# Head-pair scores multiplied over 64 partitions each, with preparatory steps moved at both ends of attention (gated cross-attention and routed experts, one core)

## The chip, the cores and the metric

The kernel runs on one core of one Trainium2 chip. The metric is the device time in microseconds of one execution. Before the change it is 591.8 us, the median of 3 runs (590.98 to 592.68).

## The reference, cut to what matters

Four batches of 512 tokens with 256 features go through 16-head cross-attention (heads of 16 features) against 512 context rows, and then through a layer that sends each token to 2 of 8 experts.

```
q = jnp.einsum('btf,hfd->bhtd', x_to, Wq) + bq[None, :, None, :]
k = jnp.einsum('bsf,hfd->bhsd', x_from, Wk) + bk[None, :, None, :]
v = jnp.einsum('bsf,hfd->bhsd', x_from, Wv) + bv[None, :, None, :]
scores = jnp.einsum('bhtd,bhsd->bhts', q, k) / jnp.sqrt(jnp.float32(DH))
attn = jax.nn.softmax(scores, axis=-1)
out = jnp.einsum('bhts,bhsd->bhtd', attn, v)
...
x = x + jnp.tanh(g_xattn[0]) * _L0_xattn_ref(_layernorm(x, axis=-1), ctx_1024, ...)
x = x + jnp.tanh(g_ffn[0]) * _L0_ffn_ref(_layernorm(x, axis=-1), ...)
```

The second line for `x` is the expert layer: a gate picks two experts per token, each expert is `silu(x w0) * (x w1)` times `wo`, and the two results are added with softmax weights.

## The kernel before, in words

**Heads, groups, slots.** The 16 heads of a batch are 4 groups (g) of 4 heads; a group is 2 pairs of heads. Queries and keys are kept as fp16 high and low parts, stacked by DMA on 64 partitions for each head: head r of a pair owns partitions 64r to 64r+63 (rows of high part, low part, a row for the maximum, padding). `QS[:, pair, :]` holds both heads of a pair. `KS[:, pair, r, :]` holds the keys of head r on its 64 partitions and zeros on the other 64, so that a matmul over all 128 partitions gives the scores of head r alone; the zeros are written once by ScalarE (`other_head_rows`).

**The two products.** For each group the kernel first computes scores with queries on partitions, 4 token tiles by 4 heads = 16 matmuls of 512 columns ("max" units, into one of three PSUM banks of `WB`), and VectorE reduces each to row maxima (`reduce_max`, L953). The 4 columns of maxima are turned by TensorE (unit "mt"), copied out by VectorE (`mrow`), and sent by DMA into the row for the maximum of `QS` (SP job `maxima`). Then `scores(n)` computes the scores once more with keys on partitions (two matmuls, one per head of a pair, into `SC`), ScalarE takes the exponential of both at once (L680, 128x1024), and `weigh(s)` multiplies with V (L1161: four heads into four 32-row strips of the bank `PV`, two instructions each because the operands are fp32).

**Slots.** There are 64 slots, 16 for each batch; slot s = 16b + 4g + st is one key tile of one group. In slot s TensorE issues, in program order: units of a first list, `scores(2s+2)`, units of a second list, `scores(2s+3)`, units of a third list, `weigh(s)`. The product with V that ends slot s is the mark by which I name places in the trace; it starts at 57.16 us in slot 0, 123.3 in slot 16, 245.8 in slot 38, 328.9 in slot 52 and 377.55 in slot 63. q stands for 4b + g, the running number of a group.

**The plan of units.** A table of numbers gives each unit a due time in slots: "xt" (turning the normalised input), "k", "q", "v" (projections of the next batch), "max", "mt", "ot" (turning the attention output), "at", "wo" (output projection), "xt2", "gate", "rank" (turning the second normalised input, router logits, ranks of tokens within experts). Sorted, they are the order of TensorE and, the same order, of VectorE, which empties the bank of each unit. Unit n uses bank n mod 3 of `WB` and so waits until unit n-3 is emptied. All engines run in program order.

**SP and POOL.** The SP queue issues, in an order sorted from due times, the 12 DMAs that stack a group's keys and queries (`stack_keys`, `stack_queries`; they wait for the scores of the same group of the batch before), 2 DMAs for a group's maxima (which wait until "mt" has been copied out), and stores. POOL makes the low halves of the expert weights (`low_part`, then the load of the part after next), and sends slot entries of ranked tokens with small indirect DMAs (`place_tile`, L533). ScalarE scales the parts (`high_part`, L640 and L642). Expert work starts after the last product with V.

The due times that the change touches:

```
return projected_slot(b) + (1.8 if b >= B - 2 else 2.3)      # input_slot: "xt2"
return gate_slot(b) + (1.1 if b >= B - 2 else 1.7)           # rank_slot: "rank"
return TT * q - 7.5, TT * q - 3.5                            # max_slots: first and last "max"
place(first + (last - first) * n / (TT * G), "max", b, g, n // G, n % G)
when = TT * q - (11.95 if g == NG - 1 else 10.8) if b else g - NG - 2   # SP: stacking
jobs.append((placed_slot(q) if q else -3.5, 1, maxima, b, g))           # SP: maxima
norms = {int(input_slot(b) - 0.2): b for b in range(B - 1)}  # ScalarE: second deviation
```

## Time and profile before

| | before |
|---|---|
| time, median of 3 runs | 591.8 us |
| profiled execution: its own time / span | 591.21 us / 589.5 us |
| granted TensorE clock, mean (1 is 2.4 GHz, 0.5 is 1.2 GHz) | 0.93 |
| PE busy | 492.2 us (83%) |
| VectorE (DVE) busy | 388.1 us (66%) |
| ScalarE (ACT) busy | 267.9 us (45%) |
| GpSimd (POOL) busy | 225.9 us (38%) |

The profiled execution took 1.7 us more than its span from the first to the last instruction. Times in rows are microseconds from the start of the span; "x4" is a count of instructions merged in one row; a bracket at the end of a row is the idle time of that engine just before, and what ended it. PEld is the loading of weights into TensorE.

### The profile page before, as it was taken

What the parts mean: (1) busy time and instruction counts of PE and PEld (TensorE: products, weight loads), DVE (VectorE), ACT (ScalarE), POOL (GpSimd) and SP (SyncE); (2) the same over time, 40 slices, a digit from 0 to 9 for tenths busy, and PEclk for the clock granted to TensorE, in tenths of its full rate; (3) what the DMA queues carried; (4) which work ended last, traced back from release to release, by engine and by line L of the source; (5) the groups of instructions that cost most, each with busy time, mean ns of one, the idle gap of its engine ahead of it and who ended that gap; (6) DMA issues with size and microseconds to landing.
All of it is one profiled execution on the core that took longest, in us unless ns stands there. A gap on an engine that the chain in (4) does not pass through costs nothing.

```text
span 589.5 us, 9074 instructions
## 1 busy us (share of the span) xinstructions
PE 492.2 (83%) x2730; PEld 243.8 (41%) x2730; DVE 388.1 (66%) x859; ACT 267.9 (45%) x325; POOL 225.9 (38%) x187
## 2 busy tenths in 40 slices
PE   4668999989887679978866965789899999999993
PEld 2312334333443223433222411246556666666662
DVE  6998797967768667778946670047856655666551
ACT  7204666965657465675735635623412222222220
POOL 7220342322304433312441061323565766545533
PEclk9856999989989889998979878989989999999998
DMA  8331114321322441323242105123245543434322
GB/s 264 113 92 60 36 52 135 102 72 37 100 75 95 63 65 36 97 75 99 56 71 71 38 1 37 19 71 71 49 36 38 73 75 55 60 50 72 55 30 35
DMA packets 35229, 40.23 MB, mean 68 GB/s; under 512 B 12624, under 2 KB 28816, under 8 KB 35184
## 3 DMA queue, kind: packets, MB, share of 16 engines
q0 software_dynamic: 12544, 24.95, 21.5%
q1 hardware_dynamic: 22640, 14.71, 10.0%
q8 instruction: 26, 0.43, 0.3%
q14 instruction: 19, 0.16, 0.1%
HBM read 23.25 MB, written 10.02 MB: 56 GB/s over the span
## 4 chain that ended last, share of the span: by engine, by line
PE 36%; DMA 19%; DVE 17%; issue 15%; POOL 5%; SPq 3%; ACT 2%; POOLq 1%; DVEq 0%; ACTq 0%
DMA out<-E,filled 13%; PE PV L1161 8%; PE WB L1091 7%; PE SC L1147 6%; DVE mx L953 4%; PE WB L1077 4%; SPq L383 3%; DMA WE<-nat 3%; PE WB L1112 3%; POOL E L570 2%; POOL out L583 2%; DMA WE<-small 2%; DVE nat L939 2%; DVE nat L938 2%; PE WB L1084 1%
## 5 line engine op out<-in xcount | busy, mean ns | idle before, releaser
L953 DVE TENSOR_REDUCE mx<-WB 128x1 f32<-128x512 f32 x256 | 164.0, 682 | 40.5 <-PE WB L1091 40.2
L680 ACT ACTIVATE E<-SC 128x1024 f32<-128x1024 f32 x128 | 126.1, 1021 | 96.5 <-PE SC L1147 96.1
L1091 PE MATMUL WB<-KS,WE 128*128 128x512 f16 x256 | 101.7, 423 | 39.7 <-DVE mx L953 15.9
L512 POOL TENSOR_TENSOR WE<-stage,WE 128x1024 f16<-128x1024 f32 x24 | 51.0, 2124 | 187.2 <-ACT stage L642 169.0
L1147 PE MATMUL SC<-WE,KS 128*128 128x512 f16 x256 | 83.1, 414 | 10.8 <-DMA WE<-small 8.9
L583 POOL DMA_INDIRECT out<-E,filled x39 | 61.8, 1585 | 71.3 <-ACT E L711 56.7
L1091 PEld LDWEIGHTS WB<-KS,WE 128*128 128x128 f16 x256 | 23.7, 102 | 127.8 <-DVE mx L953 59.8
L1161 PE MATMUL PV<-E,V 128*17 128x512 f32 x512 | 72.3, 639 | 0.6 <-ACT E L680 0.6
L704 ACT ACTIVATE E<-SC 128x512 f32<-128x512 f32 x39 | 23.3, 597 | 92.8 <-PE SC L1048 92.7
L1046 PE MATMUL SC<-WE,nat 128*128 x156 | 60.5, 388 | 5.4 <-DVE nat L1006 5.1
L1047 PE MATMUL SC<-WE,nat 128*128 x156 | 60.5, 388 | 0.0
L1048 PE MATMUL SC<-WE,nat 128*128 x156 | 60.5, 388 | 0.0
L1004 DVE CAST nat<-WB 128x256 f16<-128x256 f32 x39 | 16.5, 424 | 66.6 <-PE WB L1192 66.5
L570 POOL DMA_INDIRECT E<-rows_by_token,filled x39 | 38.8, 994 | 22.7 <-PE WB L1192 11.0
L533 POOL DMA_INDIRECT entry_by_slot<-entry,slot x32 | 31.4, 980 | 40.6 <-DVE slot L813 31.7
L1147 PEld LDWEIGHTS SC<-WE,KS 128*128 128x128 f16 x256 | 25.7, 103 | 46.2 <-DMA WE<-small 10.3
L1019 DVE CAST nat<-WB 128x512 f16<-128x512 f32 x39 | 26.5, 680 | 2.7 <-PE WB L1213 2.7
L1021 DVE TENSOR_TENSOR nat<-WB,nat 128x512 f16<-128x512 f32 x39 | 26.9, 691 | 1.3
L711 ACT ACTIVATE E<-PV,filled 128x256 f32<-128x256 f32 x24 | 11.4, 474 | 33.9 <-PE PV L1048 33.9
L1013 DVE TENSOR_TENSOR E<-SC,E 128x512 f32<-128x512 f32 x39 | 26.5, 679 | 0.0
L1046 PE MATMUL PV<-WE,nat 128*128 x96 | 26.2, 273 | 0.2 <-issue 0.2
L1047 PE MATMUL PV<-WE,nat 128*128 x96 | 26.2, 273 | 0.0
(149 smaller groups left out, 727.2 us busy)
## 6 DMA issues: line engine op xcount, KB each, us to landing
stage<-in_w POOLq DMA_DIRECT2D x16, 512.0 KB, 4.2
stage<-in_wo POOLq DMA_DIRECT2D x8, 512.0 KB, 4.4
KS<-nat SPq DMA_DIRECT2D x96, 32.0 KB, 2.1
WE<-nat SPq DMA_DIRECT2D x96, 32.0 KB, 2.0
c<-in_ctxT POOLq DMA_DIRECT2D x4, 512.0 KB, 4.6
out<-X SPq DMA_DIRECT2D x4, 512.0 KB, 3.1
rows_by_token<-xn SPq DMA_DIRECT2D x4, 512.0 KB, 2.8
X<-in_x SPq DMA_DIRECT2D x1, 1536.0 KB, 10.6
```

The lines of the kernel that those rows point to most:

```text
L512: nc.gpsimd.tensor_tensor(WE[:, e, 2 * m + 1, :], part_stage(n), WE[:, e, 2 * m, :], ALU.subtract).then_inc(s_wsplit, 1)
L533: pool.indirect_dma_start(slot_d[:, :], bass.IndirectOffsetOnAxis(slot[:, k, t:t + 1].bitcast(U32), 0), entry[:, t, k, :], None).then_inc( ...
L570: pool.indirect_dma_start(xg[:, i % NX, :], None, (rows_d[0:KNOWN, :] if i < FIRST else rows_d[:, :]), bass.IndirectOffsetOnAxis(filled[:, ...
L583: pool.indirect_dma_start((out[0:KNOWN, :] if i < FIRST else out[:, :]), bass.IndirectOffsetOnAxis(filled[:, i, 0:1].bitcast(U32), 0), ysb ...
L680: nc.scalar.activation(E[:, n % 4, :, :], SC[:, n % 2, :, :], ACT.Exp, scale=SCORE_SCALE).then_inc(s_exp, 1)
L953: last = nc.vector.reduce_max(mx[:, g % 2, tt, (j % 2) * 2 + j // 2:(j % 2) * 2 + j // 2 + 1], src, AX_X)
L1046: nc.tensor.matmul(dst, sh, mh, start=first, stop=False)
L1047: nc.tensor.matmul(dst, sh, ml, start=False, stop=False)
L1048: return nc.tensor.matmul(dst, sl, mh, start=False, stop=last)
L1091: last = nc.tensor.matmul(dst, QS[:, pair, P * tt:P * (tt + 1)], KS[:, pair, r, :], start=True, stop=True)
L1147: last = nc.tensor.matmul(SC[:, n % 2, r, :], KS[:, 2 * g + pp, r, P * st:P * (st + 1)], QS[:, 2 * g + pp, :], start=True, stop=True)
L1161: last = nc.tensor.matmul(PV[32 * j:32 * j + VW, :], V[:, b % 2, st, G * g + j, :], E[:, (2 * s + j // 2) % 4, j % 2, :], start=(st == 0), ...
```

## The change

Four things change.

1. `KS` loses its dimension r: both heads of a pair lie next to each other on their own 64 partitions, and every max and scores matmul multiplies over the 64 partitions of its head instead of 128. The zeros, their writing on ScalarE and the waits for them go.
2. The max units of one pair get one due time, so that the two heads' matmuls follow each other.
3. At the start: both memsets of padding in `QS` go to the head of VectorE's program; the statistics of the last batch and the second call of `inverse_deviation` go behind the first "mt"; on SP the first `maxima` goes ahead of the stacking of groups 2 and 3.
4. Later: "xt2", "gate" and "rank" of a batch come 0.7 to 1.1 slots later (and the second normalisation and its square root at other places before them); the 64 max units of the last batch run from slot 39.5 to 53 instead of 40.5 to 56.5, with the DMAs of their group to match.

```diff
-        KS = sb("KS", [P, H // 2, 2, S], F16)
+        KS = sb("KS", [P, H // 2, S], F16)
...
         def input_slot(b):
-            return projected_slot(b) + (1.8 if b >= B - 2 else 2.3)
+            return projected_slot(b) + (2.5 if b >= B - 2 else 3.4)
...
         def rank_slot(b):
-            return gate_slot(b) + (1.1 if b >= B - 2 else 1.7)
+            return gate_slot(b) + (1.1 if b >= B - 2 else 1.5)
...
+            if q >= NG * (B - 1):
+                first = NG * TT * (B - 1) - 8.5 + 3.4 * (q - NG * (B - 1))
+                return first, first + 3.3
             return TT * q - 7.5, TT * q - 3.5
...
-                    place(first + (last - first) * n / (TT * G), "max", b, g, n // G, n % G)
+                    place(first + (last - first) * (n - n % 2) / (TT * G), "max", b, g, n // G, n % G)
...
-                    when = TT * q - (11.95 if g == NG - 1 else 10.8) if b else g - NG - 2
+                    when = TT * q - (11.95 if g == NG - 1 else 11.4 if b == B - 1 and g == 2 else 10.8) if b else g - NG - 2 + (g >= 2)
...
-                    jobs.append((placed_slot(q) if q else -3.5, 1, maxima, b, g))
+                    jobs.append((placed_slot(q) if q else -4.2, 1, maxima, b, g))
...
-            other_head_rows(0)
             scale_weights(1, s_wk)
             first_deviation(0, TT)
             scale_weights(0, s_wq)
-            other_head_rows(1)
...
-            norms = {int(input_slot(b) - 0.2): b for b in range(B - 1)}
+            norms = {int(projected_slot(b) + 1.5): b for b in range(B - 1)}
...
             nc.vector.memset(PV[:, :], 0.0).then_inc(s_pz, 1)
+            for r in range(2):
+                nc.vector.memset(QS[64 * r + 32:64 * r + 64, :, :], 0.0).then_inc(s_qpad, 1)
...
                 if n and order[n - 1] == ("mt", 0, 0):
+                    stats(TT * (B - 1), TILES, s_stats)
                     other_preparations()
-                    inverse_deviation(TT, TILES, s_sqrt, 2)
                 for b1 in range(1, B):
                     if n == unit_after(prepared(b1) + 0.1):
+                        if b1 == 1:
+                            inverse_deviation(TT, TILES, s_sqrt, 2)
                         normalise(b1, s_xn)
                 for b1 in range(B - 1):
-                    if n == unit_after(input_slot(b1) - 0.3):
+                    if n == unit_after(input_slot(b1) - 0.7):
                         second_normalise(b1)
...
-                early_stats = [("v", 0, 0), ("v", 0, 1), ("max", 0, 0, 0, 0)]
+                early_stats = [("v", 0, 0), ("v", 0, 1)]
...
-                    last = nc.tensor.matmul(dst, QS[:, pair, P * tt:P * (tt + 1)],
-                                            KS[:, pair, r, :], start=True, stop=True)
+                    head = slice(64 * r, 64 * (r + 1))
+                    last = nc.tensor.matmul(dst, QS[head, pair, P * tt:P * (tt + 1)],
+                                            KS[head, pair, :], start=True, stop=True)
...
-                    last = nc.tensor.matmul(SC[:, n % 2, r, :], KS[:, 2 * g + pp, r, P * st:P * (st + 1)],
-                                            QS[:, 2 * g + pp, :], start=True, stop=True)
+                    head = slice(64 * r, 64 * (r + 1))
+                    last = nc.tensor.matmul(SC[:, n % 2, r, :], KS[head, 2 * g + pp, P * st:P * (st + 1)],
+                                            QS[head, 2 * g + pp, :], start=True, stop=True)
```

How the rows of an engine move, at three places. First TensorE in two slots without other units, around slot 10, before (L1091 are max matmuls, L1147 scores, L1161 the product with V):

```order
L1091 MATMUL WB<-KS,WE 128x512 x2
L1147 MATMUL SC<-WE,KS 128x512 x2
L1091 MATMUL WB<-KS,WE 128x512
L1147 MATMUL SC<-WE,KS 128x512 x2
L1091 MATMUL WB<-KS,WE 128x512
L1161 MATMUL PV<-E,V 17x512 x4
```

and the same slots after (L1076 max, L1133 scores, L1147 product with V):

```order
L1076 MATMUL WB<-KS,WE 128x512 x2
L1133 MATMUL SC<-WE,KS 128x512 x2
L1076 MATMUL WB<-KS,WE 128x512 x2
L1133 MATMUL SC<-WE,KS 128x512 x2
L1147 MATMUL PV<-E,V 17x512 x4
```

The fourth max matmul of a slot has moved from just ahead of the product with V to a place next to the third, ahead of the second scores.

Second, VectorE at the start, from the statistics of the second of three later batches on to the first normalisation for batch 1, before (L953 maxima, L965 the copy of "mt", L897 a bias, L748 to L752 `inverse_deviation`, L768 `normalise`):

```order
L737 BN_STATS st<-X 128x6 x4
L740 BN_AGGR mv<-st 128x2 x4
L742 TENSOR_SCALAR nw<-mv 128x4
L953 TENSOR_REDUCE mx<-WB 128x1 x16
L965 TENSOR_SCALAR small<-WB 4x512
L897 TENSOR_SCALAR bo_b<-bo_b,tg 128x256
L748 RECIPROCAL rstd<-sd 128x12
L749 TENSOR_TENSOR nw<-rstd 128x12
L750 TENSOR_TENSOR nw<-nw 128x12
L751 TENSOR_SCALAR nw<-nw 128x12
L752 TENSOR_TENSOR rstd<-rstd,nw 128x12
L953 TENSOR_REDUCE mx<-WB 128x1 x11
```

and after (L937 maxima, L949 the copy of "mt", L736 to L740 `inverse_deviation`):

```order
L937 TENSOR_REDUCE mx<-WB 128x1 x16
L949 TENSOR_SCALAR small<-WB 4x512
L725 BN_STATS st<-X 128x6 x4
L728 BN_AGGR mv<-st 128x2 x4
L730 TENSOR_SCALAR nw<-mv 128x4
L881 TENSOR_SCALAR bo_b<-bo_b,tg 128x256
L937 TENSOR_REDUCE mx<-WB 128x1 x12
L736 RECIPROCAL rstd<-sd 128x12
L737 TENSOR_TENSOR nw<-rstd 128x12
L738 TENSOR_TENSOR nw<-nw 128x12
L739 TENSOR_SCALAR nw<-nw 128x12
L740 TENSOR_TENSOR rstd<-rstd,nw 128x12
```

The statistics have moved behind the first 16 maxima and the copy of "mt", and `inverse_deviation` behind 12 more maxima.

Third, the SP queue at the start, from the small stores between the stackings on, before (L383 stacking, `KS` keys and `WE` queries; L396 maxima):

```order
L411 DMA out<-E 128x2x256
L383 DMA KS<-nat 16x2x512 x6
L383 DMA WE<-nat 16x1024 x6
L396 DMA WE<-small 1x2x512 x2
L383 DMA KS<-nat 16x2x512 x6
L383 DMA WE<-nat 16x1024 x6
L396 DMA WE<-small 1x2x512 x4
```

and after (L382 stacking, L395 maxima):

```order
L410 DMA out<-E 128x2x256
L395 DMA WE<-small 1x2x512 x2
L382 DMA KS<-nat 16x1024 x6
L382 DMA WE<-nat 16x1024 x6
L382 DMA KS<-nat 16x1024 x6
L382 DMA WE<-nat 16x1024 x6
L395 DMA WE<-small 1x2x512 x4
```

The maxima of the first group have moved ahead of the 12 DMAs that stack group 2.

## Rows read from the trace of the kernel before

**Rows 1.** Costliest groups: engine, line, count, busy us, mean ns, idle before

```profile
L953 DVE TENSOR_REDUCE mx<-WB 128x1 f32<-128x512 f32 x256 | 164.0, 682 | 40.5 <-PE WB L1091 40.2
L680 ACT ACTIVATE E<-SC 128x1024 f32<-128x1024 f32 x128 | 126.1, 1021 | 96.5 <-PE SC L1147 96.1
```

**Rows 2.** Windows by stage: length, then busy us per engine, clock, DMA share, GB/s

```profile
0.00:57.20 57.20, 36.22 (x94) 13.56 (x98) 47.64 (x106) 20.20 (x19) 17.93 (x26) 0.76 0.46 136
57.20:123.30 66.10, 61.45 (x325) 22.79 (x324) 53.09 (x90) 48.29 (x53) 22.35 (x15) 0.99 0.26 77
123.30:245.80 122.50, 105.20 (x539) 43.50 (x538) 88.83 (x180) 71.68 (x81) 38.80 (x29) 0.95 0.28 69
245.80:328.90 83.10, 63.17 (x345) 27.21 (x344) 57.34 (x140) 48.67 (x55) 23.59 (x20) 0.90 0.29 81
328.90:378.60 49.70, 34.76 (x201) 10.50 (x200) 20.17 (x75) 27.57 (x31) 14.92 (x12) 0.85 0.19 12
```

**Rows 3.** Chain that ended last, slot 11: start us, us, what

```profile
101.88 0.98 PE PV L1161 x8
102.86 0.54 PE WB L1091 x2
103.40 0.43 PE SC L1147 x2
...
104.70 0.98 PE PV L1161 x8
```

**Rows 4.** Timeline of the same slot, two engines

```profile
103.22 2.48 DVE L953 TENSOR_REDUCE mx<-WB 128x1 f32<-128x512 f32 x4 [0.33 <-PE WB L1091]
...
104.32 0.38 PE L1091 MATMUL WB<-KS,WE 128*128 128x512 f16 x1
...
104.63 1.05 PE L1161 MATMUL PV<-E,V 128*17 128x512 f32 x8
```

**Rows 5.** Chain that ended last, slot 3: a query projection, then VectorE's copy

```profile
69.57 1.73 PE WB L1077 x4
71.32 0.76 DVE nat L938
```

**Rows 6.** Timeline of the start, to the first product with V

```profile
26.31 1.40 DVE L737 BATCH_NORM_STATS2 st<-X 128x6 f32<-128x256 f32 x4
...
40.18 2.35 DVE L749 TENSOR_TENSOR nw<-rstd 128x12 f32<-128x12 f32 x1
...
42.57 0.17 DVE L750 TENSOR_TENSOR nw<-nw 128x12 f32<-128x12 f32 x1
...
57.16 1.05 PE L1161 MATMUL PV<-E,V 128*17 128x512 f32 x8
```

**Rows 7.** Timeline: SP sends maxima; chain: the max matmul after two stackings

```profile
81.00 1.16 SPq L396 DMA_DIRECT2D WE<-small  x2
...
92.63 0.38 PE WB L1091
```

**Rows 8.** Timeline of slots 24 to 31: three waits of TensorE

```profile
168.59 0.63 PE L1117 MATMUL WB<-ident,xn 128*128 128x128 f32 x4 [2.32 <-DVE xn L768]
...
192.78 0.39 PE L1091 MATMUL WB<-KS,WE 128*128 128x512 f16 x1 [3.90 <-DVE next_slot L815]
...
205.29 0.60 PE L1147 MATMUL SC<-WE,KS 128*128 128x512 f16 x2 [3.40 <-DMA WE<-small]
```

**Rows 9.** Timeline of slots 48 to 59, waits in the last batch

```profile
299.67 0.58 PE L1091 MATMUL WB<-KS,WE 128*128 128x512 f16 x1 [6.03 <-DMA WE<-nat]
...
341.53 0.99 POOL L533 DMA_INDIRECT entry_by_slot<-entry,slot  x1 [23.39 <-DVE slot L813]
...
353.90 0.76 POOL L502 DMA_DIRECT2D stage<-in_w  x1 [0.30 <-POOL WE L512]
...
364.65 1.89 PE L1147 MATMUL SC<-WE,KS 128*128 128x512 f16 x4 [5.46 <-DMA WE<-small]
```

**Rows 10.** DMA issues from 335 to 365 us: count, KB each, us to landing

```profile
stage<-in_w POOLq DMA_DIRECT2D x1, 512.0 KB, 11.1
```

More of the change, by code:

```diff
@@ L60, in program @@
         ident = sb("ident", [P, P], F32)
-        pad = sb("pad", [P, 1], F32)
         WE = sb("WE", [P, NE, 6, KD * HID], F16)
@@ L381, in stack @@
                         rows = slice(64 * r + DH * o, 64 * r + DH * (o + 1))
-                        to = QS[rows, 2 * g:2 * g + 2, :] if t == 0 else KS[rows, 2 * g:2 * g + 2, r, :]
+                        to = QS[rows, 2 * g:2 * g + 2, :] if t == 0 else KS[rows, 2 * g:2 * g + 2, :]
                         sp.dma_start(to, nat[DH * i:DH * i + DH, t, part, :, :]).then_inc(s_stack[g], 16)
@@ L470, in _ @@
             pool.dma_start(c32[:, :, :], ctxT[0].rearrange("(k p) s -> p k s", p=P)).then_inc(s_ctx, 16)
-            nc.gpsimd.memset(pad[:, :], 0.0).then_inc(s_pad, 1)
             step(nc.gpsimd.memset(ident[:, :], 0.0))
@@ L477, in pad_keys @@
             def pad_keys(r):
-                nc.gpsimd.memset(KS[64 * r + 32:64 * r + 64, :, r, :], -MSCALE).then_inc(s_kpad, 1)
+                nc.gpsimd.memset(KS[64 * r + 32:64 * r + 64, :, :], -MSCALE).then_inc(s_kpad, 1)
                 pool.wait_ge(s_kpad, r + 1)
@@ L642, in high_part @@
                 nc.scalar.activation(part_stage(n), part_stage(n), ACT.Copy, scale=WSCALE).then_inc(s_w16, 1)
-            def other_head_rows(r):
-                if r == 0:
-                    act.wait_ge(s_pad, 1)
-                rows = slice(64 * (1 - r), 64 * (2 - r))
-                nc.scalar.activation(KS[rows, :, r, :], pad[rows, 0:1].rearrange("p (a n) -> p a n", a=1).broadcast_to(
-                    [64, H // 2, S]), ACT.Copy).then_inc(s_zpad, 1)
             def scale_weights(t, loaded):
@@ L875, in _ @@
             nc.vector.memset(PV[:, :], 0.0).then_inc(s_pz, 1)
+            for r in range(2):
+                nc.vector.memset(QS[64 * r + 32:64 * r + 64, :, :], 0.0).then_inc(s_qpad, 1)
             dve.wait_ge(s_x0, 16)
             stats(0, TT, s_stats)
-            def pad_queries(r):
-                nc.vector.memset(QS[64 * r + 32:64 * r + 64, :, :], 0.0).then_inc(s_qpad, 1)
-            pad_queries(0)
             inverse_deviation(0, TT, s_sqrt, 1)
```

5 lines of the change are left out of this document (removed).

## The prediction

> **What bounds the kernel now.** I read the page's costliest groups first. VectorE's 256 row maxima (L953) take 164 us and ScalarE's 128 exponentials 126 us, and both wait mostly for TensorE [rows 1]. Then I cut the span at products with V: 57 us to the first one, 321 us of attention, and 210.9 us (589.5 less 378.6) of expert work, which the change leaves alone. No engine is full over a stretch: between 123.3 and 245.8 us TensorE is busy 105.2 of 122.5 us and VectorE 88.8; between 245.8 and 328.9 it is 63.2 and 57.3 of 83.1 [rows 2]. So the limit changes from place to place, and I read the chain that ended last in each. In a slot without other units it is TensorE alone: product with V 0.98, two max matmuls 0.54, scores 0.43, and so on, 2.82 us from one product with V to the next [rows 3]. VectorE does its four reductions in 2.48 us there, 0.62 each, and waits 0.33 [rows 4]. In slots with a projection the matmuls (1.73 us) and VectorE's two copies (0.76 each) follow each other [rows 5]. Elsewhere the chain runs through single long steps and waits, or through SP and DMA [rows 6 to 9].
>
> **A. The start, -3 us.** The zero writes on ScalarE and the memset between the query copies lie beside the loads and the key projection and give at most some tenths. The statistics (1.40 us and two short steps) go behind the first 16 maxima, but stay in VectorE's line ahead of the first scores; that shifts, it does not save. `inverse_deviation` has one step of 2.35 us where the like step beside it takes 0.17 [rows 6]; GpSimd's bias addition is released just ahead of it. It now comes after 12 reductions, when that is over: -2.2. The scores ahead of the first product with V run at half clock (the mean is 0.76 up to there) [rows 2], where a pair takes twice its 0.43 [rows 3]; two pairs side by side give -0.9. The earlier SP place of the first `maxima` pushes the stackings of groups 2 and 3 back, queue first: 12 DMAs each, and group 2 is wanted only just ahead of 57 us; hidden. If the slow step stays slow, -1; if the statistics' move saves as well, -4.5.
>
> **B. Slots 1 to 16, -1 us.** The maxima of group 2 leave at 81.00, SP then issues 12 stacking DMAs, and the max matmul that needs them starts at 92.63: 11.6 us [rows 7]. The same loop (mt of a group, stacking two groups on, its max units) comes three times up to slot 16: 35 of 66.1 us that no faster matmul shortens. The key DMAs become one run of 1024 elements instead of two of 512, which I count at nothing. In projection slots, three banks bind: the fourth max unit now stands ahead of the projection, so the projection waits for one reduction more (+0.62), while the product with V no longer waits for the two copies (-0.4 to -0.5). I take zero. Bounds: 0, and -4 if a third of the 13 us in which VectorE is idle here [rows 2] goes.
>
> **C. Slots 17 to 38, -10 us.** A slot without other units becomes a loop over the banks. From the first max matmul 0.42 to its reduction (the chain has the product with V at 104.70, the timeline at 104.63, so that 102.86 is about 102.8 there, and the reduction starts at 103.22), 0.62 for it, an estimated 0.06 to the fourth max matmul, which waits for that bank, 0.22 for it, then scores, 0.1 into the product with V (it starts 0.31 after the last max matmul, at 104.32, where a matmul takes half of 0.43), and 0.98 for it [rows 3, 4]. With the two heads' scores side by side (0.22) that is 2.62, one after the other (0.43) 2.83, against 2.82 now. Side by side is not shown for halves of the rows: bounds 0.43 and 0.22. The nearest row is the product with V, whose four strips of columns take 0.98 for 8 fp32 matmuls, where four fp32 matmuls of 512 columns over the whole array take 1.73 [rows 3, 5]; I take 0.22. Of the 22 slots 14 have no query or key projection: 0.2 in those without other units, and 0.43, both pairs, where others make TensorE the limit, about 0.3 on average, give -4.4. The second normalisation stood next to its consumer, and TensorE waited 2.32; its square root now comes earlier and "xt2" later: -2.3. "rank" held VectorE until TensorE had waited 3.90, and behind it the maxima landed so late that TensorE waited 3.40 more [rows 8]. Now "mt" and its DMAs go ahead of rank and of `place_tile`: -3.4, and -1.5 of the 3.90, since the rank steps still stand between max units. The change of matmul form has a price: a unit over all rows between max matmuls now has it on both sides. The 36 such units of these slots, 0.1 twice, make 7.2; most lies behind VectorE's waits, and I charge 1.6. Sum -10. Bounds: 0 (no pairing, other waits in their place) and -18 (half of VectorE's 33.7 idle us).
>
> This is the place where a page speaks against the change. TensorEngine Tiling (Array Packing) of the Trainium skill, section Key Properties, says that changing the tiling mode, unlike changing the tile, drains TensorE. The trace agrees at the one change it holds, with 0.1 us. By the rule with every drain on the path the charge would be 7.2 and the result 573.
>
> **D. Slots 39 to 52, -5 us.** Of the last batch, 70 max units instead of 56 now stand in these slots: VectorE's 57.3 becomes 66. Waits: 0.33 a slot, 4.6 for 14 slots [rows 4]; the stacking of the last group is issued behind the mt of two groups before and has about 9 to 10 us where it needs 11.6 [rows 7], and meets indirect DMAs as the one before did, which cost 6.03 [rows 9]; I count 6 for it and 1.5 for the rest. 78 against 83.1 now. Bounds: 69 (waits of two tenths a slot), and 89 (two more stackings late, each with a stretch at half clock).
>
> **E. Slots 53 to 63, -6 us.** Without max units ScalarE sets the pace. It is busy 27.6 of 49.7 us here [rows 2], and the wait of 5.46 for maxima, with scores at 1.89 after it instead of 0.86, goes away [rows 9], since the last "mt" now precedes rank. But rank comes later: from the first slot entries (341.53) the part load is issued 12.4 us later [rows 9] and lands 11.1 after that [rows 10], 23.5 in all. ScalarE wants that part at slot 60, five slots behind the new rank, which are 10 exponentials of 1.02 [rows 1] and some 3 us of other work. It stalls about 10, and the rest of the exponentials queue behind. 27.6, 10, and about 6 for the chain of "xt2", "gate" and "rank" make 43.6. Bounds: 36 (load lands in 4) and 52 (all of it late).
>
> **Sum.** -3 -1 -10 -5 -6 is -25. Against the profiled execution, 591.2 us (span 589.5 and 1.7 around it), that gives 566; the median of the runs lies 0.6 above, so I predict 567.
>
> **Rivals.** (1) The two heads' matmuls don't run side by side. For it: rows show it for columns alone. Lost are 0.9 in A, 4.4 in C, and about 3 in the dense slots of D: 575, chance 0.20. The Trainium skill, TensorEngine Tiling (Array Packing), Theoretical Speedup, gives up to 2 times for a contraction of at most 64, and so speaks against this rival; no run here shows it. (2) The stackings bind in the last batch: TensorE waits for two of them as long as it did at 299.67, with the half clock behind it (two of 8 us in place of the 6 of D, and one of 4 in C): about 580, chance 0.12. (3) Everything is given back to the loop of rows 7, which then sets each group: 591, chance 0.05. (4) Slower: TensorE's clock. The means of the last three stretches are 0.95, 0.90 and 0.85 [rows 2], and behind the wait at 364.65 four score matmuls took 1.89 instead of 0.86 [rows 9]. With the same product in half the time TensorE is idle more often in short gaps. Its work in attention would be 264.6 less at most 55, about 210 us at full clock; a slot of 4.6 on average then has 3.3 of TensorE, and 6.6 at half clock, 2 us more. If 13 of the 64 slots stay at half clock in addition, the gain of 25 is gone; at 25 of them the time is about 591 + 25, 616. Against it: in attention TensorE is idle a quarter of the time between 245.8 and 328.9 and the mean is still 0.90. Chance 0.08.
>
> **How the numbers follow.** The forecast has 0.55, the rivals 0.20, 0.12, 0.05 and 0.08. The forecast's own range is 552 to 578 (the bounds of A to E, which rarely fall on one side together). With rivals 1 and 2 the range is 548 to 586; outside lie rivals 3 and 4 and little on the low side. A change of 0.3%, 1.8 us, is about what this measurement can tell. Faster 0.87, same 0.05, slower 0.08.
>
> **What would show it.** Right: first product with V near 54; scores of a pair starting within some 0.02 us of each other, slots without other units at 2.6; maxima of the group after rank not waited for; last max reduction near slot 53; a wait of ScalarE for the last weight part at slot 60. Wrong: pairs at 0.43 (rival 1); TensorE waiting on stacking DMAs three times or more after slot 39 (rival 2); clock means under 0.85 in attention without long gaps (rival 4). The largest doubt is D and E, where one late DMA costs as much as all pairing gives.

## Result, and the profile after

The changed kernel takes 584.4 us (median of 4 runs, 583.0 to 585.4) against 592.2 for the kernel before beside it: 0.986, interval 0.983 to 0.990. I had predicted 567 in a range of 548 to 586. The sign and the range hold; the size does not: 8 us are gained where 25 were forecast. The profiled execution has a span of 583.5 us. In the page's groups of the changed kernel, the lines that answer to [rows 1], and the scores:

```profile
L937 DVE TENSOR_REDUCE mx<-WB 128x1 f32<-128x512 f32 x256 | 160.3, 681 | 39.9 <-PE WB L1076 39.3
L668 ACT ACTIVATE E<-SC 128x1024 f32<-128x1024 f32 x128 | 126.2, 1022 | 76.2 <-PE SC L1133 75.4
...
L1133 PE MATMUL SC<-WE,KS 64*128 64x512 f16 x256 | 58.3, 417 | 17.5 <-ACT E L668 17.2
```

ScalarE waits 20 us less for scores, VectorE's 256 maxima take 160.3 us, 164.0 before, and it waits for TensorE nearly as long as it did (39.3 us, 40.2 before). Windows by stage of the changed kernel, cut at the same products with V as [rows 2] (length, busy us of PE, PEld, DVE, ACT, POOL, granted clock, DMA share, GB/s):

```profile
0.00:54.10 54.10, 34.15 (x90) 12.01 (x90) 46.45 (x106) 12.83 (x16) 17.88 (x25) 0.74 0.48 141
54.10:119.00 64.90, 56.06 (x325) 16.58 (x324) 52.52 (x91) 47.96 (x52) 22.13 (x15) 0.97 0.27 80
119.00:236.60 117.60, 100.91 (x540) 34.90 (x538) 86.46 (x180) 72.11 (x81) 38.37 (x30) 0.90 0.27 71
236.60:323.60 87.00, 64.18 (x354) 23.56 (x352) 62.31 (x144) 44.73 (x50) 24.15 (x20) 0.86 0.30 72
323.60:372.90 49.30, 28.49 (x191) 9.19 (x190) 14.39 (x72) 31.00 (x36) 14.90 (x12) 0.79 0.22 23
```

The start is 3.1 us shorter, slots 1 to 16 by 1.2, slots 17 to 38 by 4.9; slots 39 to 52 are 3.9 us **longer**, the rest of attention 0.4 shorter. The granted clock is lower than before in every stretch. What the faster pace of the last batch was meant to save is there: slots 52, 55 and 59 take 21.1 us less together (a slot's time runs from the product with V before to its own). It is lost again at three places: slots 39 to 41 take 6.7 us more, slots 48 to 50, around the stacking of the last group, 3.4 more, and slot 61 takes 14.0 more. Timeline of slot 49 (start us, us, engine, what; idle before in brackets; L382 is the stacking, L531 the slot entries, L500 the load of a weight part):

```profile
288.00 1.25 SPq L395 DMA_DIRECT2D WE<-small  x2
...
289.29 4.53 SPq L382 DMA_DIRECT2D KS<-nat  x6
...
293.86 3.75 SPq L382 DMA_DIRECT2D WE<-nat  x6
...
296.70 0.75 POOL L500 DMA_DIRECT2D stage<-in_w  x1 [0.30 <-POOL WE L510]
...
305.55 0.61 PE L1076 MATMUL WB<-KS,WE 64*128 64x512 f16 x2 [8.22 <-DMA WE<-nat]
...
307.14 1.91 PE L1147 MATMUL PV<-E,V 128*17 128x512 f32 x8
```

SP sends the stacked rows of the last group only behind the maxima that wait for "mt"; the last one is issued at 297 and lands 8.4 us later, and TensorE waits 8.22. Behind the wait the product with V takes 1.91 in place of 1.05: half clock. Slot 49 took 14.2 us, 5.9 before. The kernel before had this wait one slot earlier (6.03 us, the first row of [rows 9]), and its slot 48 took 9.9 us where it now takes 2.5, so the three slots 48 to 50 together, 23.7 us against 20.3, are the fair comparison. Timeline of slots 59 to 61 of the same execution:

```profile
348.00 0.97 POOL L531 DMA_INDIRECT entry_by_slot<-entry,slot  x1 [0.30 <-issue]
...
351.43 0.75 POOL L500 DMA_DIRECT2D stage<-in_w  x1 [0.30 <-POOL WE L510]
...
361.77 1.06 ACT L638 ACTIVATE WE<-stage 128x1024 f16<-128x1024 f32 x1 [12.34 <-DMA stage<-in_w]
...
364.89 0.61 PE L1133 MATMUL SC<-WE,KS 64*128 64x512 f16 x2 [14.26 <-ACT E L668]
...
367.38 1.91 PE L1147 MATMUL PV<-E,V 128*17 128x512 f32 x8
```

The load that ScalarE wants at slot 60 is issued behind eight slot entries (the first row is the last of them), so ScalarE waits 12.34 us and TensorE, queued behind it, 14.26, again with half clock after it. Slot 61 took 17.8 us, 3.8 before.

What the forecast had from the product is there. Timeline of slot 11 (2.69 us, 2.82 before):

```profile
99.01 0.39 PE L1076 MATMUL WB<-KS,WE 64*128 64x512 f16 x2
...
99.24 0.38 PE L1133 MATMUL SC<-WE,KS 64*128 64x512 f16 x2
...
99.44 2.48 DVE L937 TENSOR_REDUCE mx<-WB 128x1 f32<-128x512 f32 x4 [0.21 <-PE WB L1076]
99.45 0.38 PE L1076 MATMUL WB<-KS,WE 64*128 64x512 f16 x1
...
100.18 0.39 PE L1076 MATMUL WB<-KS,WE 64*128 64x512 f16 x1 [0.35 <-DVE mx L937]
...
100.72 1.05 PE L1147 MATMUL PV<-E,V 128*17 128x512 f32 x8
```

Two max matmuls together take 0.39 us, as long as one alone (0.38), and the next pair starts 0.23 later: the heads run side by side, which settles the mechanism of rival 1. Behind the pairs the slot is bound by VectorE, whose four reductions take 2.48 of its 2.69 us. TensorEngine Tiling (Array Packing) of the Trainium skill, section Theoretical Speedup, gives up to 2 times for this; the rows agree.

### The profile page after: what moved, and what is told of

It is laid out like the page before. It is cut to its first block, busy times and chain, and to the rows that moved or that the text cites. A ratio compares the mean times of both kernels' runs of the same rounds, so it can differ in the third digit from the quotient of the medians.

```text
span 583.5 us, 9070 instructions
## 1 busy us (share of the span) xinstructions
PE 474.7 (81%) x2730; PEld 222.4 (38%) x2730; DVE 383.1 (66%) x859; ACT 260.2 (45%) x323; POOL 225.6 (39%) x186
## 4 chain that ended last, share of the span: by engine, by line
PE 33%; DVE 21%; issue 16%; DMA 16%; POOL 6%; SPq 4%; ACT 2%; POOLq 1%; DVEq 0%; ACTq 0%
DMA out<-E,filled 10%; DVE mx L937 8%; PE PV L1147 7%; PE WB L1061 5%; PE WB L1076 5%; SPq L382 4%; DMA WE<-nat 3%; PE WB L1097 2%; PE SC L1133 2%; POOL E L568 2%; PE WB L1068 2%; DMA stage<-in_w 2%; POOL out L581 2%; DVE nat L922 2%; DVE nat L923 2%
## 5 line engine op out<-in xcount | busy, mean ns | idle before, releaser
L937 DVE TENSOR_REDUCE mx<-WB 128x1 f32<-128x512 f32 x256 | 160.3, 681 | 39.9 <-PE WB L1076 39.3
L1076 PE MATMUL WB<-KS,WE 64*128 64x512 f16 x256 | 80.8, 442 | 36.2 <-DVE mx L937 16.9
L1147 PE MATMUL PV<-E,V 128*17 128x512 f32 x512 | 76.2, 671 | 0.7 <-ACT OT L614 0.4
L1133 PE MATMUL SC<-WE,KS 64*128 64x512 f16 x256 | 58.3, 417 | 17.5 <-ACT E L668 17.2
L1076 PEld LDWEIGHTS WB<-KS,WE 64*128 64x128 f16 x256 | 18.2, 95 | 130.1 <-DVE mx L937 69.5
L531 POOL DMA_INDIRECT entry_by_slot<-entry,slot x32 | 31.3, 977 | 31.1 <-DVE slot L801 21.9
L638 ACT ACTIVATE WE<-stage 128x1024 f16<-128x1024 f32 x24 | 25.3, 1055 | 12.3 <-DMA stage<-in_w 12.3
L627 ACT ACTIVATE turned<-WB 128x512 f32<-128x512 f32 x24 | 14.2, 596 | 33.0 <-PE WB L1091 13.9
L1133 PEld LDWEIGHTS SC<-WE,KS 64*128 64x128 f16 x256 | 12.7, 96 | 40.1 <-ACT E L668 25.1
```

Of the source, the lines that this page charges most:

```text
L531: pool.indirect_dma_start(slot_d[:, :], bass.IndirectOffsetOnAxis(slot[:, k, t:t + 1].bitcast(U32), 0), entry[:, t, k, :], None).then_inc( ...
L937: last = nc.vector.reduce_max(mx[:, g % 2, tt, (j % 2) * 2 + j // 2:(j % 2) * 2 + j // 2 + 1], src, AX_X)
L1076: last = nc.tensor.matmul(dst, QS[head, pair, P * tt:P * (tt + 1)], KS[head, pair, :], start=True, stop=True)
L1133: last = nc.tensor.matmul(SC[:, n % 2, r, :], KS[head, 2 * g + pp, P * st:P * (st + 1)], QS[head, 2 * g + pp, :], start=True, stop=True)
L1147: last = nc.tensor.matmul(PV[32 * j:32 * j + VW, :], V[:, b % 2, st, G * g + j, :], E[:, (2 * s + j // 2) % 4, j % 2, :], start=(st == 0), ...
```

## The experiments

**Theory.** The change does what it says, and two of its own due times take most of it back, by transfers that come late (the stacking of the last group, the load of the last part) and the half clock behind them. **Rivals.** The product is worth nothing, or its shorter matmuls let the clock fall so far that it is worth nothing. The runs come in six sets, each on one chip with the kernel before beside it, and each ratio is to the kernel before of the same set. That kernel measured 592.2, 587.7, 587.5, 587.8, 594.6 and 586.3 us in the six, so ratios are compared across sets, and microseconds within one. Even so the changed kernel itself has 0.986 in one set and 0.992 in another: a difference of 0.006 between two sets shows nothing. "Old pace" means the last batch's max units at the due times of before.

### Product and places apart

The product with paired max units, all else as before (`e1_product`):

```diff
-        KS = sb("KS", [P, H // 2, 2, S], F16)
+        KS = sb("KS", [P, H // 2, S], F16)
...
-                    place(first + (last - first) * n / (TT * G), "max", b, g, n // G, n % G)
+                    place(first + (last - first) * (n - n % 2) / (TT * G), "max", b, g, n // G, n % G)
```

> The kernel before with the product alone changed (KS without its dimension r, 64 partitions for each head, no zeros, both heads' max units at one due time), every other step at its old place. Theory (the heads of a pair run side by side, and what that gives was lost later at two DMA waits of the new places): the pairs give 0.1 to 0.2 us in slots without other units and 0.2 to 0.4 where TensorE is the limit, and the old waits stay: 584 to 588 us, scores busy near 58 us in place of 83. Rival 1 (the product gives nothing, the measured gain is that of the places): 591 to 593.

Measured: 1.000 (0.997 to 1.003), as the rival had it. The same without the second edit (`e11_product_unpaired`):

> The kernel before with the product alone changed, and the order of the units exactly as before. Theory: the paired due times cost 0.2 us in some 20 slots, so without them the product alone is worth something: 0.990 to 0.996 of the kernel before, where the paired one measured 1.000. Rival (the old waits take up whatever the product frees): 0.998 to 1.002.

Measured: 0.998 (0.995 to 1.000), again the rival. The pairs do save where nothing else binds: in the profile of this run slots 10 and 11 take 2.48 us each, 2.82 before. Other slots are longer, above all 24 and 40 (9.8 and 9.7 us, 7.5 each before). In slot 24 the V projection, 1.89 us before, runs at half clock:

```profile
157.73 3.64 PE L1073 MATMUL WB<-w,c 128*128 128x256 f32 x8
```

The new places with the old product (`e2_places`: the first edit reversed in the changed kernel, with the zeros and the 128-partition matmuls):

> The changed kernel with the old product (KS with zeros, 128 partitions, the zeros written by ScalarE), every step at its new place. Theory: the start keeps 2 of its 3 us, the waits of 8.2 us (stacking, slot 49) and 12.3 us (weight part, slot 60) stay, and the pairs' share is gone: 588 to 594 us. Rival 1 (product worth nothing): 583 to 586.

Measured: 1.001 (0.997 to 1.004), 589.0 us, in the range of the theory. The same with the old pace (`e12_places_old_pace`):

> The old product (KS with zeros, 128 partitions) at the new places, but with the last batch at its old pace. Theory (the product carries its own share once the waits of the pace are gone): 0.983 to 0.992 of the kernel before, 5 to 10 us over the run with the new product. Rival (the places without the pace are the whole gain): 0.972 to 0.978.

Measured: 0.982 (0.979 to 0.986), just below the range of the theory. So the product alone gives nothing that can be measured, and the new places with the pace give nothing without the product. But the places without the pace give 1.8%, and the pace takes that away again.

### The pace of the last batch

The changed kernel once more (`e0_after`), and with the old pace (`e7_old_pace`):

```diff
-            if q >= NG * (B - 1):
-                first = NG * TT * (B - 1) - 8.5 + 3.4 * (q - NG * (B - 1))
-                return first, first + 3.3
             return TT * q - 7.5, TT * q - 3.5
...
-                    when = TT * q - (11.95 if g == NG - 1 else 11.4 if b == B - 1 and g == 2 else 10.8) if b else g - NG - 2 + (g >= 2)
+                    when = TT * q - (11.95 if g == NG - 1 else 10.8) if b else g - NG - 2 + (g >= 2)
```

> The changed kernel once more, unaltered, beside the variants of this call: 0.985 to 0.988 of the kernel before, about 7 to 9 us less, and a wait of 8 us for stacked queries in slot 49.

> The changed kernel with the last batch's max units and maxima at their old due times (four slots for a group in place of 3.4). Theory (the faster pace takes the waits for maxima out of slots 52 to 59, 19 us there, and pays for it with the stacking wait of slot 49): the wait of slot 49 shrinks to 4 to 7 us, the waits for maxima return, and the time is 2 to 8 us over the changed kernel. Rival (the pace moved the waits and saved nothing): within 2 us of it.

Measured: 0.992 (0.989 to 0.995) for the changed kernel, less of a gain than I expected, and 0.974 (0.969 to 0.978) with the old pace: 583.5 and 572.2 us. My theory said the pace was worth 2 to 8 us; it costs 11. In the old-pace run TensorE waits for VectorE's reduction and for maxima again, as the first two rows of its timeline show, but the load of the last part no longer stalls ScalarE, since the max units in slots 53 to 57 give it time:

```profile
326.25 0.61 PE L1073 MATMUL WB<-KS,WE 64*128 64x512 f16 x1 [5.18 <-DVE mx L934]
...
338.14 1.03 PE L1130 MATMUL SC<-WE,KS 64*128 64x512 f16 x4 [3.59 <-DMA WE<-small]
...
341.99 1.06 ACT L635 ACTIVATE WE<-stage 128x1024 f16<-128x1024 f32 x1 [0.32 <-DMA stage<-in_w]
```

The stretches of four profiles, in us with the mean granted clock behind (slots 39 to 63 are where they part). They come from three sets, and the profiled executions of the second and third columns are the fastest of their kernels, 6 us under the medians:

| stretch | before | changed, again | old pace | old pace, old product |
|---|---|---|---|---|
| slots 17 to 38 | 122.5, 0.95 | 112.0, 0.95 | 112.9, 0.95 | 114.3, 0.97 |
| slots 39 to 52 | 83.1, 0.90 | 89.0, 0.79 | 71.1, 0.90 | 77.1, 0.91 |
| slots 53 to 63 | 48.7, 0.85 | 44.8, 0.85 | 48.5, 0.79 | 47.5, 0.89 |

With the old pace slots 39 to 52 take 12 us less than before, and 18 less than with the new pace in the same set. The product's share is read better from runs of one set: with the old pace the old product has 576.6 us and the new one 570.9 (`e12_places_old_pace` and `e9_unpaired_old_pace`), with the new pace 589.0 and 579.4 (`e2_places` and `e3_unpaired`), intervals apart both times. The two new ones have one due time for each max unit, which makes no measurable difference (next section). So at the new places the product is worth 6 to 10 us, and at the old ones nothing that can be measured.

### The order of a pair

The changed kernel with one due time for each max unit (`e3_unpaired`: the second edit of the first experiment reversed), and the same with the old pace (`e9_unpaired_old_pace`):

> The changed kernel with the due times of the max units as before (one for each unit, so that the fourth of a slot stands behind the scores again). Theory: the adjacency of the two heads carries part of the product's gain, 0.1 us in some 20 slots and more in crowded ones: 585 to 589 us. Rival (scores pairs carry it all, adjacency of the max units is free): 583.5 to 585.5.

> The changed kernel with the last batch's old pace and, besides, one due time for each max unit as before (the heads of a pair no longer next to each other among the max units; the scores still are). Theory (the fourth max unit between the scores and the product with V lets VectorE run without a gap, 2.49 us a slot, while the paired order leaves it 0.21 idle, 2.69): 0.2 us in some 20 slots, 3 to 5 us under the old-pace run, 0.965 to 0.970 of the kernel before. Rival (adjacency is free or helps): 0.972 to 0.978.

Measured: 0.987 (0.983 to 0.991) and 0.972 (0.968 to 0.976), where the paired kernels have 0.986, 0.992 and 0.974: no difference that can be measured, and the theory was wrong both times. Timeline of VectorE in slots 10 to 12 of the first:

```profile
97.66 7.61 DVE L937 TENSOR_REDUCE mx<-WB 128x1 f32<-128x512 f32 x12 [0.17 <-PE WB L1076]
```

Twelve reductions without a gap: slots without other units take 2.48 us unpaired, 2.69 paired. Slot 3, with a projection, takes 5.2 unpaired and 4.0 paired. That the two cancel is my reading; the slots between them do not all follow it.

### The late transfers

The load ahead of the slot entries (`e4_early_load`), the last stacking ahead of the maxima of group 1 (`e5_stack_early`), and the entries of batch 1 four slots later (`e6_place_late`), one line each:

```diff
-(0.3 + 0.01 * t if b == B - 2 else 1 + 1.3 * t)
+(0.8 + 0.01 * t if b == B - 2 else 1 + 1.3 * t)
...
-(11.95 if g == NG - 1 else 11.4 if b == B - 1 and g == 2 else 10.8)
+(13.3 if q == NG * B - 1 else 11.95 if g == NG - 1 else 11.4 if b == B - 1 and g == 2 else 10.8)
...
-(0.3 + 0.01 * t if b == B - 2 else 1 + 1.3 * t)
+(0.3 + 0.01 * t if b == B - 2 else (5 if b == B - 3 else 1) + 1.3 * t)
```

> The changed kernel with the slot entries of batch 2 sent half a slot later on GpSimd's list, so that the low half of part 21 and the load of the last part go ahead of them. Theory (the 17.8 us of slot 60 are the late load: 12.3 us of wait, and some 2 us of half clock behind it): the load is issued some 14 us earlier, near 336, ScalarE no longer waits for it, and the slot entries leave as early as before: 569 to 573 us. Rival (the expert part can't start earlier, because its slot entries come back only at 360 us whatever the load does): 578 to 584.

Measured: 0.975 (0.970 to 0.979), 573.9 us. Slot 61 took 5.3 us, and ScalarE's wait is gone. DMA issues of this run from 330 to 352 us, when the load has no entries ahead of it:

```profile
stage<-in_w POOLq DMA_DIRECT2D x1, 512.0 KB, 3.6
```

and of the changed kernel from 335 to 366 us, behind eight of them:

```profile
stage<-in_w POOLq DMA_DIRECT2D x1, 512.0 KB, 10.3
```

So the load was late twice over: issued late, and slow behind the entries. The theory has the mechanism right, but not the size: against the changed kernel's 0.986 and 0.992 the gain is 7 to 10 us, where the theory's times stood 11 to 15 under it.

> The changed kernel with one place moved: SP stacks the last group (batch 3, group 3) ahead of sending the maxima of group 1, not behind. Theory (slot 49 takes 14 us because the stacking leaves late, at 289.3, behind the maxima that wait for mt, and lands among other DMAs): it leaves some 3 us earlier, when the scores of slot 46 are done; the wait of 8.2 us falls to 2 to 5 and the half clock behind it goes in part: 3 to 7 us under the changed kernel. Rival (the landing, not the issue, is late, because of the part load at 296.7 and the slot entries beside it): within 2 us of the changed kernel.

Measured: 0.987 (0.983 to 0.991), 580.7 against 583.5 us for the changed kernel beside it; the wait at slot 49 is 5.0 us, 7.8 beside it. The wait did what was expected. The time, 2.8 us less with the two intervals overlapping, does not decide between theory and rival.

> The changed kernel with the slot entries of batch 1 sent four slots later, behind the stacking of the last group. Theory that the indirect DMAs hold up the landing (8.4 us against 2.0 at the median): the stacked queries land near 300 in place of 305.4, 4 to 6 us under the changed kernel. Rival (the issue is late, or the 512 KB load of a weight part holds them up): within 2 us of it.

Measured: 580.3 us, but the runs spread from 570.9 to 582.8, so the time decides nothing. The wait at slot 49 is 3.5 us in its trace, with the stacking at its old place and the 512 KB load still beside it. Of the eight entries of batch 1 only two leave in that time, behind the stacking, and the landing comes some 4 us sooner:

```profile
300.37 0.61 PE L1076 MATMUL WB<-KS,WE 64*128 64x512 f16 x2 [3.45 <-DMA WE<-nat]
```

A version that starts the pace one slot later, with single due times and the early load (`e10_later_start`):

```diff
-                first = NG * TT * (B - 1) - 8.5 + 3.4 * (q - NG * (B - 1))
+                first = NG * TT * (B - 1) - 7.5 + 3.4 * (q - NG * (B - 1))
```

> A version put together from the runs so far: one due time for each max unit, slot entries of batch 2 behind the load of the last part, and the last batch's max units at the new pace but starting one slot later (from 40.5). Theory (the pace hurt by what it pushed against: the crowded slots 39 to 41, the stacking of the last group, and the load at slot 60): the stacking has 3 us more, the load is early: 0.960 to 0.970 of the kernel before. Rival (any faster pace than the stacking can follow is lost): 0.972 to 0.985.

Measured: 0.981 (0.978 to 0.984), the rival's range. Theory wrong: the maxima of group 1 are later too, and the stacking still stands behind them. TensorE's wait has moved to slot 50, which took 15.2 us:

```profile
310.56 0.61 PE L1076 MATMUL WB<-KS,WE 64*128 64x512 f16 x2 [10.84 <-DMA WE<-nat]
```

All three edits of this section together, the pace kept (`e13_three_fixes`); then the old pace with "rank" two slots later, behind the last maxima (`e14_late_rank`):

```diff
-            return gate_slot(b) + (1.1 if b >= B - 2 else 1.5)
+            return gate_slot(b) + (1.1 if b == B - 1 else 3.0 if b == B - 2 else 1.5)
```

> The changed kernel, new pace kept, with three places moved together: the last group stacked ahead of the maxima of group 1, the slot entries of batch 1 sent four slots later, those of batch 2 behind the load of the last part. Theory (the pace loses only by these late transfers): the stall of slot 60 goes (some 12 us) and of the 8 us at slot 49 at most 2 stay, 0.960 to 0.970 of the kernel before, level with the old pace or better. Rival (the pace also overfills slots 39 to 48, where VectorE and TensorE take turns, and lets the clock fall): 0.972 to 0.980.

> The changed kernel with the old pace in the last batch, and rank of batch 2 two slots later, behind the last max units and their mt (slot 57). Theory (what helped in slots 29 to 31, mt and its transfers ahead of rank, helps here too: waits of 5.2 and 3.6 us go, and the load of the last part leaves ahead of the slot entries): 4 to 7 us under the old-pace run, 0.962 to 0.968 of the kernel before. Rival (rank and its entries come too late for the expert part, which then waits): 0.972 to 0.980.

Measured: 0.953 (0.949 to 0.957) and 0.961 (0.956 to 0.966), 567.8 and 573.5 us, the first better than expected and the second at the good edge. With the pace kept and only these three due times moved the gain is 27 us, so most of what was missing is lost at late transfers and not by the pace as such. Slots 39 to 63 take 114.4 and 114.1 us in the two profiles, 133.8 in the changed kernel's second profile, 119.6 with the old pace alone. Neither the wait at slot 49 nor the one at slot 60 is in the first one's timeline:

```profile
297.61 0.38 PE L1076 MATMUL WB<-KS,WE 64*128 64x512 f16 x2
...
342.42 1.07 ACT L638 ACTIVATE WE<-stage 128x1024 f16<-128x1024 f32 x1
```

What it still had was slot 34, at 10.0 us (5.5 in the changed kernel's second profile). Timeline of that slot: VectorE's copy of keys waits for the stacking that still reads `nat`, and the projection behind it runs at half clock (3.78 us in place of 1.98):

```profile
209.89 0.75 DVE L922 TENSOR_SCALAR nat<-WB,bq_s 128x512 f16<-128x512 f32 x1 [3.69 <-DMA WE<-nat]
...
212.68 3.78 PE L1061 MATMUL WB<-c,w 128*128 128x512 f32 x4
```

The last two runs share a set: the entries of batch 0 sent later too, with the pace (`e17_four_fixes`), and the old pace with late "rank" and late entries of batches 0 and 1 (`e18_old_pace_fixes`). The cut is of the first, against the run with three moved places:

```diff
-(0.8 + 0.01 * t if b == B - 2 else (5 if b == B - 3 else 1) + 1.3 * t)
+(0.8 + 0.01 * t if b == B - 2 else 5 + 1.3 * t)
```

> The run with three moved places, and the slot entries of batch 0 sent four slots later too. Theory (slot 34 took 10.0 us there because VectorE's copy of keys waited 3.7 us for stacked queries, which landed beside these entries, and TensorE fell to half clock behind it): slot 34 takes 5 to 6 us, 3 to 5 us under the run with three, 0.945 to 0.951 of the kernel before. Rival (the wait of slot 34 comes and goes by itself, it was 1.2 us in one run of the changed kernel): within 2 us of it, 0.950 to 0.956.

> The changed kernel with the old pace in the last batch, rank of batch 2 behind its maxima, and the slot entries of batches 0 and 1 sent four slots later. Theory (once no transfer is late, the pace itself is worth nothing, since it moves max units and removes none): within 3 us of the run beside it with the pace kept. Rival (the pace is worth what it takes out of slots 52 to 59): 5 us or more over it.

Measured: 0.966 (0.961 to 0.970) and 0.961 (0.957 to 0.965), 567.0 and 563.5 us. Slot 34 took 5.1 us in both, as the theory said, but in the first the entries now stand beside the next stacking, and slot 39 took 14.6:

```profile
242.62 0.61 PE L1076 MATMUL WB<-KS,WE 64*128 64x512 f16 x2 [5.85 <-DMA WE<-nat]
```

So the first gains nothing: its ratio is 0.966 where the run with three moved places had 0.953 on another chip, outside the ranges of theory and rival both. In slots 17 to 38 it is 7.0 us shorter than that run, in slots 39 to 63 it is 9.1 longer.

The pace kept is 3.5 us over the pace undone here, and the intervals overlap; in the set before it was 5.7 us under (567.8 and 573.5). These versions differ in more than the pace ("rank", the stacking, the load). So with the transfers mended neither a gain nor a loss by the pace is shown. All four beat the kernel before and the changed one, by 19 to 27 us under the kernel before.

### TensorE's clock

Every pair of score matmuls computed twice, with the old pace (`e15_scores_twice`) and in the product alone (`e16_product_twice`):

```diff
-                for r in range(2):
+                for r in (0, 1, 0, 1):
```

> The changed kernel with the old pace, and every pair of score matmuls computed twice into the same bank (idle work, the result unchanged). Clock theory (the halved product leaves TensorE idle more often, and the half clock that follows eats the gain): the clock in attention rises towards that of the old product (0.97, 0.91, 0.89 in the last three stretches against 0.95, 0.90, 0.79), and the time stays within 3 us of the old-pace run, though 0.22 us of matmul is added 128 times. Rival (TensorE's time counts as such, the clock is no cause): 6 to 14 us over the old-pace run, 0.983 to 0.997 of the kernel before.

> The kernel before with the product alone changed (order as before), and every pair of score matmuls computed twice. Clock theory: the product alone measured 0.998 because TensorE spends 88 us of attention at half clock in place of 45; doubled work brings the clock back, and the time is no longer than without the doubling: 0.990 to 0.999. Rival (clock no cause): 1.002 to 1.010.

Measured: 0.980 (0.975 to 0.985) and 1.008 (1.005 to 1.011), about 4 and 6 us over their kernels without the doubling (0.974 and 0.998, in other sets). Windows of the last two stretches of attention, with the old pace:

```profile
232.06:303.15 71.09, 56.47 (x336) 20.73 (x334) 53.95 (x129) 45.20 (x50) 24.30 (x20) 0.90 0.39 86
303.15:351.70 48.55, 33.16 (x201) 9.09 (x201) 23.47 (x87) 31.12 (x36) 14.28 (x12) 0.79 0.20 25
```

and with the scores twice:

```profile
242.80:320.98 78.18, 59.20 (x393) 22.13 (x391) 53.91 (x129) 45.81 (x51) 23.56 (x20) 0.93 0.37 80
320.98:371.67 50.69, 36.10 (x241) 10.99 (x241) 23.52 (x86) 31.03 (x35) 14.28 (x12) 0.87 0.22 22
```

The clock is higher with more work in these two, and 128 pairs at 0.22, 28 us of matmuls, cost only 4 to 6; that TensorE had time to spare behind the other engines would give the same. The doubled work was not free: the second run falls in the rival's range, the first between the two. That the clock takes the product's whole gain at the old places is not shown. The product alone at its old order does have clock means of 0.89, 0.81 and 0.70 in the last three stretches of its profile, under 0.95, 0.90 and 0.85 before [rows 2]. That profile, of another set, is 5.3 us ahead of the profile before at slot 16, and 2.4 ahead at slot 63. How much of that is cause and how much follows from the longer waits stays open.

## Why the prediction was wrong

**A, start, -3: right.** The first product with V is at 54.1. The step of 2.35 us takes 0.17 behind its new place. In the paired order it is made up as I had it: the product alone has that product at 56.2 (`e1_product`, 0.9 us earlier), and the places take 2.1 more. It is not the only way there: with unpaired units the product alone has it at 54.2 (`e11_product_unpaired`), the step still at 2.35.

**B, slots 1 to 16, -1: right.** -1.2 in the first profile, -0.8 in the second.

**C, slots 17 to 38, -10: right in kind, unsteady in size.** -4.9 in the first profile of the changed kernel, -10.5 in the second. The places alone give -8.2 here in the old-pace run with the old product, where I had 7.2 for the three waits; slots 29 to 31, behind "rank", take 12.9 us in the changed kernel, 18.8 before. The old-pace run with the new product is 1.4 us shorter again, where I had 4.4 less 1.6. The 5.6 us between the two profiles of one kernel come from two slots more than any other: slot 24 (6.4 and 4.0 us) and slot 34 (6.9 and 5.5), with clock and landing as shown.

**The change of form: right for one change.** From an output projection behind a product with V to the next max matmul it is 1.93 us (237.62 to 239.55) where the kernel before has 1.83 (246.80 to 248.63), so 0.10 at a change, as I had charged. What all of them cost together (my 1.6) no run shows by itself. TensorEngine Tiling (Array Packing) of the Trainium skill, section Key Properties, states that changing the tiling mode drains TensorE; the rows fit that.

**D, slots 39 to 52, -5: this step failed; +3.9.** I put 66 us of VectorE and waits of 12 us; VectorE was busy 62.3 and idle 24.7, so it is the waits that were wrong, by 12.7 us. Two of them can be named. For the stacking of the last group I counted 6 us, the size of the wait before; it was 8.2, and half clock followed, which I had left to a bound. With slots 48 to 50 at 23.7 us, 20.3 before, this is the smaller part; with the transfers moved the three slots take 13.8 (`e13_three_fixes`), so even the old wait was there to be gained. And I had no price for the earlier start: the max units from slot 39.5 on meet VectorE's statistics and the V projections, and slots 39 to 41 took 27.2 us, 20.5 before and 21.0 with the old pace. In slot 39 VectorE has eight reductions in a row behind the statistics, four in the old-pace run; the max matmuls wait for them, and the product with V and the V projection behind them run at half clock (1.91 and 3.47 us in place of 1.05 and 1.99). Timeline of the changed kernel:

```profile
242.37 4.87 DVE L937 TENSOR_REDUCE mx<-WB 128x1 f32<-128x512 f32 x8
243.11 0.39 PE L1076 MATMUL WB<-KS,WE 64*128 64x512 f16 x1 [2.26 <-DVE mx L937]
...
248.42 3.47 PE L1068 MATMUL WB<-w,c 128*128 128x256 f32 x8
```

The step's root is that I read the pace as work moved out of slots 53 to 56 and took the waits as they stood; in the old-pace profile the stretch is 12 us shorter than before. Rival 2 was the nearer description (one stacking binds, not the two of its price).

**E, slots 53 to 63, -6: this step failed; -0.4.** The stall was found (at slot 60, for the last part) but its cost was set too low: 12.3 us for my 10, and ScalarE busy 31.0 for my 27.6. The rest, my 6 for the chain of "xt2", "gate" and "rank", is 6.0. The 27.6 was the kernel before's, and the change itself brings work into these slots: the square root of the second normalisation and the table loads around it on ScalarE, which ended before slot 53 there, now reach 1.8 us into them. Timeline of the changed kernel:

```profile
324.17 1.28 ACT L668 ACT_TABLE_LOAD   x1
```

Above all I set the stall beside a gain instead of asking what would remove it. One due time half a slot later takes the stall away, and with the old pace ScalarE waits 0.32 us for that load.

**Rivals.** 1 (not side by side) falls by the rows of slot 11. 3 (all given back to the loop of [rows 7]) falls for the whole change, whose 8 us are clear of noise; for the product alone its outcome came true, 1.000 and 0.998, and whether by that loop is not shown. 4 had the clock fall, and it fell in every stretch of attention, but the kernel is not slower; its price was far too high.

**The sum.** The -25 us that I forecast are within reach of the change's parts, but not in the change as it stands: with the pace kept and three transfers moved the gain is 27 us, with a fourth moved 19 on another chip, and with the old pace, late "rank" and late entries 23. As it stands the change gives 8, so the order of the transfers takes about two thirds back. That the total lay inside my range is the width of the range, not a right account: two of the five steps failed.

## What to carry to other kernels

Where units are moved to an earlier slot, move the transfers that feed them first and read what each queue holds ahead of them; here one due time on GpSimd's list (7 to 10 us) was worth about as much as all the halved matmuls (6 to 10 at the new places). A wait that is priced in a forecast is also a place to repair: ask who is ahead of it on its queue. And do not judge parts of a change alone: the product at the old places and the places with the old product were each worth nothing, and both together 0.8 to 1.4%, or 2.6% once the pace was out.

## What the runs showed of the hardware that I had not expected

**Small indirect DMAs hold up what is behind them.** A 512 KB load landed in 3.6 us alone and in 10.3 behind eight indirect DMAs of 128 entries. Their own end came late too. In the last run but one (`e17_four_fixes`) the landings of the eight entries can be read: the first came 4.3 us after its issue, the last 9.1, and the median is 9.0. In two others SP's reads show it: with the old pace the eighth was issued by 330.4 us, and SP's reads of the entries, which wait for it, start at 340.1; in the early-load run it is 350.5 and 360.1, with no load behind them. Stacking DMAs, which are on another queue, landed 8.4 us after their last issue, with such entries beside them (the median on the page is 2.0). DMA: Bandwidth & Descriptors of the Trainium skill, section Queues, rings and completion order, states that the write to a DMA's semaphore lands only after every earlier write of the same DMA engine, whatever its queue. The rows fit that; no run here tells it apart from the packets' own delay.

**One kernel, two clocks.** Windows of the changed kernel's first profile, around slot 24:

```profile
158.00:162.00 4.00, 4.00 (x15) 1.73 (x8) 1.71 (x3) 3.10 (x5) 0.00 (x0) 0.50 0.34 121
```

and of its second:

```profile
158.00:162.00 4.00, 4.00 (x28) 1.88 (x24) 3.16 (x7) 3.94 (x6) 0.00 (x0) 1.00 0.28 114
```

Up to 157 us the two executions stand within 0.4 us of each other. Then TensorE is granted 1.2 GHz in one and 2.4 in the other, and slot 24 takes 6.4 and 4.0 us. A difference of 2 to 5 us between two profiles of such a kernel need not be the change.
